# The first layer's ternary feed-forward: each quantising as four single steps between the attention's steps

### What does this kernel compute?

```python
def _act_quant(x):
    scale = 127.0 / jnp.clip(jnp.max(jnp.abs(x), axis=-1, keepdims=True), 1e-05)
    xq = jnp.clip(jnp.round(x * scale), -128.0, 127.0) / scale
    return x + jax.lax.stop_gradient(xq - x)

def _bitlinear(x, w):
    return jnp.einsum('bsi,oi->bso', _act_quant(x), _weight_quant(w))
gate = jax.nn.silu(_bitlinear(x, w_gate))     # 256 -> 1024
up = _bitlinear(x, w_up)                      # 256 -> 1024
return _bitlinear(gate * up, w_down)          # 1024 -> 256
...
x = x + _L0_attn_ref(_layernorm(x, axis=-1), L0_attn_w_attn, L0_attn_w_proj)
x = x + _L0_xattn_ref(_layernorm(x, axis=-1), ctx_768, ...)
x = x + _L0_ffn_ref(_layernorm(x, axis=-1), L0_ffn_w_gate, L0_ffn_w_up, L0_ffn_w_down)
x = x + _L1_attn_ref(_layernorm(x, axis=-1), L1_attn_W)
x = x + _L1_xattn_ref(_layernorm(x, axis=-1), ctx_768, ...)
x = x + _L1_ffn_ref(_layernorm(x, axis=-1), L1_ffn_w_gate, L1_ffn_w_up, L1_ffn_w_down)
```

### Which lines change?

The quantising of the normed tile (`b_norm`) and of the hidden tile (`b_quant`) was one step of the list each. Each is now four steps: the absolute maximum (with the norm ahead of it in `b_norm`), the three one-column operations that make the scale, the multiply and round, and the subtract and clip. The new steps have planned costs (120 and 250 each), and the planned total of the feed-forward goes from 47000 to 59000. The waits of one part for the one before are kept by number in `part_done`, and the semaphores' counts are computed from sequence and tile, since a step's name now has a part number. The core of the diff:

```diff
 def ffn0_steps(b):
     def pieces(t, stage):
         if stage == 0:
-            yield ("b_norm", b, t), 0
+            for i in range(4):
+                yield ("b_norm", b, t, i), 120
         elif stage == 1:
             yield ("b_T", b, t), 250
         elif stage in (2, 3):
             yield ("b_gate", b, t, stage - 2), 560
             yield ("b_up", b, t, stage - 2), 560
             if stage == 3:
-                yield ("b_quant", b, t), 0
+                for i in range(4):
+                    yield ("b_quant", b, t, i), 250
         elif stage == 4:
             yield ("b_hT", b, t), 750
...
     opening = FRONT0 + VALUES + EXPS + 2 * MAXIMA
-    cross0, cross1, weights0, weights1, weights_fp4, ffn0, ffn1 = 78000, 48000, 58000, 25000, 43800, 47000, 94000
+    cross0, cross1, weights0, weights1, weights_fp4, ffn0, ffn1 = 78000, 48000, 58000, 25000, 43800, 59000, 94000
...
-            def quantised(src, tmp, dst, si):
-
-                note(e.tensor_reduce(si[:, 0:1], src, op=ALU.max, axis=AX.X, apply_absolute_value=True))
-                after()
-                note(e.tensor_scalar(si[:, 0:1], si[:, 0:1], 1e-5, None, ALU.max))
-                after()
-                note(e.reciprocal(si[:, 1:2], si[:, 0:1]))
-                after()
-                note(e.tensor_scalar(si[:, 1:2], si[:, 1:2], 127.0, None, ALU.mult))
-                after()
-                note(e.tensor_scalar(tmp, src, si[:, 1:2], ROUND, ALU.mult, ALU.add))
-                after()
-                return e.tensor_scalar(dst, tmp, ROUND, 127.0, ALU.subtract, ALU.min)
-
-            def b_norm(b, t):
+            def quantised_part(i, src, tmp, dst, si):
+
+                if i == 0:
+                    note(e.tensor_reduce(si[:, 0:1], src, op=ALU.max, axis=AX.X, apply_absolute_value=True))
+                elif i == 1:
+                    note(e.tensor_scalar(si[:, 0:1], si[:, 0:1], 1e-5, None, ALU.max))
+                    after()
+                    note(e.reciprocal(si[:, 1:2], si[:, 0:1]))
+                    after()
+                    note(e.tensor_scalar(si[:, 1:2], si[:, 1:2], 127.0, None, ALU.mult))
+                elif i == 2:
+                    note(e.tensor_scalar(tmp, src, si[:, 1:2], ROUND, ALU.mult, ALU.add))
+                else:
+                    return e.tensor_scalar(dst, tmp, ROUND, 127.0, ALU.subtract, ALU.min)
+
+            def b_norm(b, t, i):
                 number, si = xn_b_uses("ffn", 0, b, t), b_sc[:, t % 4]
                 xn = xn_b[number % 2]
-                if t == 0:
-                    arena_clear(go, "ffn", 0, b)
-                xn_b_free(number)
-                note(normed(xn[:, :], b, "b", t))
-                after()
+                if i == 0:
+                    if t == 0:
+                        arena_clear(go, "ffn", 0, b)
+                    xn_b_free(number)
+                    note(normed(xn[:, :], b, "b", t))
+                    after()
+                    if t >= 4:
+                        go.wait_ge(*empty("b_down", b, t - 4))
+                else:
+                    go.wait_ge(dve_own, part_done["bx"])
+                if i < 3:
+                    quantised_part(i, xn[:, :], b_xqf, b_xq[:, t % 2], si)
+                    part_done["bx"] = own[0]
+                    return
                 if t >= 2:
                     go.wait_ge(*full("b_T", b, t - 2))
-                if t >= 4:
-                    go.wait_ge(*empty("b_down", b, t - 4))
-                quantised(xn[:, :], b_xqf, b_xq[:, t % 2], si).then_inc(b_xq_made, 1)
+                quantised_part(i, xn[:, :], b_xqf, b_xq[:, t % 2], si).then_inc(b_xq_made, 1)
...
-            def b_quant(b, t):
-                si = b_sc[:, t % 4]
-                go.wait_ge(*empty("b_up", b, t, 0))
-                go.wait_ge(*empty("b_up", b, t, 1))
+            def b_quant(b, t, i):
+                si, hid = b_sc[:, t % 4], b_hid[:, t % 2]
+                if i == 0:
+                    go.wait_ge(*empty("b_up", b, t, 0))
+                    go.wait_ge(*empty("b_up", b, t, 1))
+                else:
+                    go.wait_ge(dve_own, part_done["bh"])
+                if i < 3:
+                    quantised_part(i, hid, hid, b_hq[:, t % 2], si)
+                    part_done["bh"] = own[0]
+                    return
                 if t >= 2:
                     go.wait_ge(*full("b_hT", b, t - 2))
-                quantised(b_hid[:, t % 2], b_hid[:, t % 2], b_hq[:, t % 2], si).then_inc(b_hq_made, 1)
+                quantised_part(i, hid, hid, b_hq[:, t % 2], si).then_inc(b_hq_made, 1)
                 note(e.tensor_scalar(si[:, 5:6], si[:, 0:1], tern_scale[:, 2:3], 1.0 / 127.0, ALU.mult, ALU.mult))
+                part_done["b_out", t % 4] = own[0]
 
             def b_down(b, t):
                 bank = bank_of("b_down", b, t)
                 go.wait_ge(*full("b_down", b, t))
-                after()
+                go.wait_ge(dve_own, part_done["b_out", t % 4])
```

More of the change, by code:

```diff
@@ L1061, in b_T @@
                 bv = bank[:, 0:P].bitcast(BF16)
-                go.wait_ge(b_xq_made, nth["b_norm", b, t] + 1)
+                go.wait_ge(b_xq_made, b * NT + t + 1)
                 go.wait_ge(*free("b_T", b, t))
@@ L1080, in b_hT_ @@
                 bh = bank[:, :].bitcast(BF16)
-                go.wait_ge(b_hq_made, nth["b_quant", b, t] + 1)
+                go.wait_ge(b_hq_made, b * NT + t + 1)
                 go.wait_ge(*free("b_hT", b, t))
@@ L1487, in b_gate @@
                 if t >= 2 and half == 0:
-                    go.wait_ge(b_hq_made, nth["b_quant", b, t - 2] + 1)
+                    go.wait_ge(b_hq_made, b * NT + t - 1)
                 e.scalar_tensor_tensor(b_hid[:, t % 2, cols], b_sig[:, cols], 1.0, bank[:, :], ALU.add,
@@ L1496, in b_up @@
                 go.wait_ge(*empty("b_gate", b, t, half))
-                go.wait_ge(b_scales_made, nth["b_norm", b, t] + 1)
+                go.wait_ge(b_scales_made, b * NT + t + 1)
                 e.scalar_tensor_tensor(b_hid[:, t % 2, cols], bank[:, :], b_sc[:, t % 4, 3:4], b_hid[:, t % 2, cols],
                                        ALU.mult, ALU.mult).then_inc(vector_emptied, 1)
-            def b_quant(b, t):
-                si = b_sc[:, t % 4]
-                go.wait_ge(*empty("b_up", b, t, 0))
-                go.wait_ge(*empty("b_up", b, t, 1))
+            def b_quant(b, t, i):
[9 more added lines that the diff above has]
+                    return
                 if t >= 2:
                     go.wait_ge(*full("b_hT", b, t - 2))
-                quantised(b_hid[:, t % 2], b_hid[:, t % 2], b_hq[:, t % 2], si).then_inc(b_hq_made, 1)
+                quantised_part(i, hid, hid, b_hq[:, t % 2], si).then_inc(b_hq_made, 1)
                 note(e.tensor_scalar(si[:, 5:6], si[:, 0:1], tern_scale[:, 2:3], 1.0 / 127.0, ALU.mult, ALU.mult))
+                part_done["b_out", t % 4] = own[0]
             def b_down(b, t):
```

### What did one profiled run look like?

One profiled execution on the slowest core, in us unless ns is written; L12 is line 12 of the kernel. 1 busy time (PEld: TensorE's weight loads), 2 busy tenths in 40 slices (PEclk: granted clock), 3 DMA queues, 4 the chain that ended last, 5 costly groups with the idle time before them and its releaser, 6 DMA issues. The chain is left out here.

```text
span 3008.8 us, 43268 instructions
## 1 busy us (share of the span) xinstructions
PE 2408.8 (80%) x16030; PEld 1410.1 (47%) x16030; DVE 1944.5 (65%) x4585; ACT 1443.0 (48%) x3177; POOL 734.8 (24%) x1088
## 2 busy tenths in 40 slices
PE   4897879868789777688778877877988689879767
PEld 2444435434445433344345444544555356546545
DVE  2654576577465787565766568656756676667667
ACT  2455434434433343334545566645755566657411
POOL 0010012100012002120023332333543344446322
PEclk8998889989899897898999989987999889889889
DMA  6244321112402103311121121222121211220000
GB/s 174 61 111 93 91 77 38 29 44 44 134 18 48 45 2 72 89 32 25 45 58 29 39 54 30 46 57 40 31 49 29 66 25 44 57 52 8 26 29 15
DMA packets 95376, 154.74 MB, mean 51 GB/s; under 512 B 12062, under 2 KB 79782, under 8 KB 88542
## 3 DMA queue, kind: packets, MB, share of 16 engines
q1 hardware_dynamic: 87358, 120.85, 17.9%
q0 software_dynamic: 7808, 31.13, 3.4%
HBM read 102.92 MB, written 49.02 MB: 50 GB/s over the span
## 5 line engine op out<-in xcount | busy, mean ns | idle before, releaser
L1724 ACT ACTIVATE prob<-bank 128x512 f32<-128x512 f32 (+3 forms) x768 | 346.5, 495 | 391.5 <-PE bank L841 199.2
L1277 DVE TENSOR_REDUCE row_max<-bank 128x1 f32<-128x512 f32 (+3 forms) x768 | 385.5, 550 | 203.0 <-PE bank L824 177.9
L1763 ACT ACTIVATE prob<-prob 128x512 f32<-128x512 f32 (+3 forms) x768 | 368.0, 523 | 118.0 <-DVE prob L1328 116.3
L821 PE MATMUL bank<-SK,SQ 102*128 102x512 bf16 (+3 forms) x768 | 246.0, 359 | 97.7 <-DMA SK<-const_ones_rows 40.2
L1969 POOL TENSOR_TENSOR prob<-prob,Y 128x128 f32<-128x128 f32 x512 | 239.2, 489 | 272.1 <-ACT prob L1763 270.7
L841 PE MATMUL bank<-SQ,SK 105*128 105x512 bf16 (+3 forms) x768 | 247.9, 355 | 54.3 <-DVE row_max L1277 19.1
L1027 PE MATMUL bank<-arena 128*128 128x385 f32 (+2 forms) x640 | 256.2, 528 | 33.8 <-DMA arena<-VO_dram 21.0
L909 PE MATMUL bank<-SQ,SK 96*128 96x512 bf16 (+3 forms) x768 | 209.6, 349 | 88.0 <-DVE prob L1328 65.8
L1055 PE MATMUL bank<-arena 128*128 128x256 f32 (+1 forms) x960 | 261.5, 401 | 3.1 <-DVE arena L1422 1.4
L1328 DVE TENSOR_SCALAR prob<-bank 128x512 int32<-128x512 int32 (+3 forms) x384 | 202.5, 548 | 67.2 <-PE bank L909 65.7
L1658 ACT ACTIVATE arena<-bank 128x256 f32<-128x256 f32 (+5 forms) x260 | 131.8, 510 | 194.9 <-PE bank L758 65.9
(11 more groups left out here) (207 smaller groups left out, 4519.2 us busy)
## 6 DMA issues: line engine op xcount, KB each, us to landing
qk_dram<-qk_parts SPq DMA_DIRECT2D x128, 192.0 KB, 2.8
SQ<-qk_dram SPq DMA_DIRECT2D x32, 384.0 KB
SK<-qk_dram SPq DMA_DIRECT2D x32, 384.0 KB
SQ<-qk_dram SPq DMA_DIRECT2D x32, 256.0 KB
SK<-qk_dram SPq DMA_DIRECT2D x32, 256.0 KB
A_dram<-arena SPq DMA_DIRECT2D x48, 154.0 KB
VO_dram<-arena SPq DMA_DIRECT2D x48, 154.0 KB
arena<-fp_gu_dram POOLq DMA_DIRECT2D x4, 1408.0 KB, 6.5
```

The costliest lines, as they stand in the source:

```text
L821: mm = e.matmul(bank[:, 0:width], SQ[s][0:MAX_ROW, h, t * P:(t + 1) * P], SK[s][0:MAX_ROW, h, k0:k0 + width], start=True, stop=True)
L1277: e.reduce_max(row_max[:, h, t, half:half + 1], bank[:, 0:max_width(t, half)], AX.X).then_inc(vector_emptied, 1)
L1724: e.activation(prob[number % NPROB][:, 0:width], bank[:, 0:width], ACT.Exp).then_inc(scalar_emptied, 1)
L1763: e.activation(pr, pr, ACT.Square, bias=EPS_POW / 2, scale=0.5).then_inc(squared, 1)
```

### How long did it take before?

| | before |
|---|---|
| median of 3 runs | 3006.21 us (2999.2 to 3007.65) |
| the profiled execution, its own time | 3010.13 us |
| span of its trace | 3008.8 us |
| TensorE (PE) busy | 2408.8 us, 80% |
| TensorE weight load (PEld) busy | 1410.1 us, 47% |
| VectorE (DVE) busy | 1944.5 us, 65% |
| ScalarE (ACT) busy | 1443.0 us, 48% |
| GpSimd (POOL) busy | 734.8 us, 24% |
| granted TensorE clock, mean | 0.898 |

### Faster or slower?

Change in run time: +0.70%.

| | before | after |
|---|---|---|
| median, same chip | 3002.99 us (2999.2 to 3007.65, 4 runs) | 3024.29 us (3021.12 to 3027.42, 4 runs) |
| ratio | 1 | 1.0070, 95% interval 1.0049 to 1.0091 |
| span of the trace | 3008.8 us | 3022.3 us |

A forecast was written before the change was run, and what follows sets the result against it. The prediction took TensorE's waits for VectorE's uncut quantising blocks in four feed-forward stretches as the limit: 52 us, about half removed, so 3006 less 25 gives about 2981 us, range 2952 to 3004.

The forecast's parts named there:

- What bounds the stretch: First layer's feed-forward: TensorE idles 23% against 14% in cross-attention, as attention's emptyings stand behind VectorE's long quantising blocks.
- the block that I had shown: Quantising of a hidden tile, holding VectorE from 707.94 to 711.17 us, 3.2 us, with attention's small emptyings behind it.
- half of 52 us of waits: TensorE's waits for feed-forward VectorE work: 12.9 us per stretch, 52 us over four; about half, 26 us, was to go.
- the new planned total as a gain: Feed-forward total 47000 to 59000: up to 15% more attention work beside it (59 of 137 against 47 of 125), denser cross-attention.
- the way to the other side: Cross-attention has less to hide behind, gate products wait behind attention's steps: 3 us per stretch and phase, 3018 us; chance 0.09.

### Why was the prediction wrong?

I had forecast 2981 us, 25 us faster; measured were 3024.29 us against 3002.99, 21 us slower. The main cause is the raised planned total of the feed-forward (47000 to 59000), which moved attention's steps from beside the cross-attention to beside the feed-forward: with that total put back and everything else of the change kept, the kernel went from 1.0070 of the time before to 0.9971.

**What bounds the stretch: gain there, way not shown.** I had said that TensorE stands behind VectorE's long quantising blocks, as it idled 23% of the feed-forward stretch against 14% in cross-attention. The stretch that I had read, 637 to 763 us, held 26.5 us behind the feed-forward's end; the feed-forward itself (637 to 736.5 us) had TensorE idle for 25% and VectorE busy for 89%, so the reading of its limit stands. But behind the block that I had shown, the next on VectorE was the feed-forward's own addition to X (711.48 us) and not an emptying of attention's. With the planned total put back, the kernel took 2999.09 us against 3008.24, 0.29% less (0.16 to 0.42%). That run also shifts attention's steps within the feed-forward, which no run tested alone. At the new total, where the cut can be taken away without moving any other step, the ratio is 1.0106 without it (1.0087 to 1.0125) and 1.0070 with it (1.0049 to 1.0091). So the cut gains some 9 to 11 us where I had put 26. That it does so by TensorE's waits, as I had said, is not shown: their sum is 302 us before and 299 with the old total, and 322 us without and with the cut at the new one.

**The term that was mis-sized: half of 52 us of waits.** I had taken each block as cut by attention's steps. In the trace after the change, 17 of the 32 hidden quantisings still run uninterrupted (20 of 32 with the old total), as the attention steps between the parts (exponentials, value products, loads) often use no VectorE. And what went did not go from the sum. Over the four feed-forwards and cross-attentions, TensorE's waits for the gate product and for the last part of a quantising were 51 us, as I had it, and fell to 27 us with the old total. But all its waits only fell from 302 to 299 us, with those for attention's row maxima up from 39 to 47, for operands by DMA from 36 to 43, and for ScalarE's copies from 30 to 36.

**The step that failed: the new planned total as a gain.** I had read 59 of 137 instead of 47 of 125 of the planned cost as more attention work beside the feed-forward and denser cross-attention, a part of the improvement, and the sum had no term for what it costs. The same fractions say that cross-attention gets fewer of attention's steps (78 of 137 instead of 78 of 125), and the list has 197 instead of 214 beside the first. With the total raised and the quantising left in one block the kernel took 3040.76 us against 3008.24, 1.06% more. With the cut and the old total it was 0.29% less, with both 0.70% more.

I had named this as the way to the other side, at 3018 us, but with a chance of 0.09, and with cross-attention, left with less to hide behind, as what gets slower. In sequence 0 it did not get slower: it took 159.1 us with 197 attention steps beside it and 159.1 with 214 and the old total. With the 17 steps less, TensorE was busy for 4.7 us less (59 matmuls fewer) and idle for 4.7 us more (21.6 against 16.9), most of it for the cross-attention's own subtraction (9.2 us against 6.3) and a normalising (1.9 us against none). The feed-forward took 134.4 us with 163 steps and 112.7 with 134: 21.7 us for 29 steps. The moved work cost time where it went, and gave nothing back where it left. With the steps taken from the later weight folding instead, cross-attention had its steps back and still took 157.7 us, the feed-forward grew to 140.8 for 173 steps, the folding gave 13.0 us back, and the kernel took 3010.18 us against 3009.62 (ratio 1.0021).

Of the 21.7 us, TensorE's idle time is 8.3 (35.1 us against 26.8, length less busy time), among it a new wait of 5.1 us for attention's operands, whose load now comes later in the list, in this stretch. Its busy time is 13.4 more (99.3 against 85.9), for 69 more matmuls and a granted clock of 0.85 instead of 0.89.

**Where it lies: beside sequence 0.** With the new share of attention's steps beside sequence 0 only, the kernel took 1.0048 of the time before, with it beside sequences 1 to 3 only 0.9976, and with it nowhere 0.9971. In sequences 1 to 3 cross-attention gives back what the feed-forward takes (31 us against 30).

Why the first cross-attention gives nothing back and the others do can be read in part, though no run tested it alone. The list says which steps left. Between the first and last tile of sequence 0's cross-attention, exponentials fell from 89 to 75 and value products from 23 to 19, which VectorE has no part in, while row maxima, which VectorE empties, rose from 77 to 81. VectorE's busy time there went from 91.1 to 92.6 us. In sequence 1 the maxima fell from 83 to 75 and VectorE's busy time from 94.3 to 88.7 us, and TensorE's idle time did not rise (18.1 us with the old total, 17.0 with the new one); in sequence 2 they fell from 82 to 66. So a guess that fits is that the first stretch lost mostly steps that cost VectorE nothing.

**Is there a better share in between?** With the total moved as far the other way (35000) the kernel took 1.0029. So the old 47000 beats 12000 to either side; finer steps were not tried.

### What carries over to other kernels?

When a change to a merged schedule also retunes the budget, test the two apart: here the cut gained 0.3 to 0.4% and the budget lost 1%. The worth of moving cover is the slope of both stretches at the present point (what a step more or less does to the length of each), not their idle shares; here 29 steps more cost 21.7 us in one stretch while 17 fewer gave back nothing in the other. A block on VectorE was broken up only where steps that use VectorE stood between its parts, in 15 of 32 cases; count those before counting a gain.

### What did the runs show of the hardware?

The same list of instructions does not take the same time to a few microseconds. The kernel before, in 23 runs side by side, took 2995.66 to 3017.22 us, 0.7% apart, with a mean granted clock of 0.894 to 0.901; the five slowest had 0.894 to 0.898, the five fastest 0.898 to 0.901. Between the first cross tile and the last feed-forward tile of layer 1, where no kernel here changes anything, the kernel before and the one with the cut at the old share have the same 6649 matmuls:

```profile
1926.90:3005.40 1078.50, 881.71 (x6649) 556.54 (x6648) 720.99 (x1674) 576.92 (x1335) 444.97 (x688) 0.90 0.16 38
```

```profile
1923.50:2994.20 1070.70, 873.75 (x6649) 551.82 (x6648) 721.23 (x1674) 576.92 (x1336) 445.95 (x688) 0.91 0.16 38
```

The second took 7.8 us less, all of it in TensorE's busy time (8.0 us less), at a clock of 0.91 instead of 0.90. Only 3.4 of the 11.2 us between these two traces arise before it, where the change acts. So the 0.29% is measured, but the traces place only about 3 us of it where the change acts. Whether the rest follows from the changed timing ahead of it or from these two executions alone stays open; a difference of 8 us lies well within the 21.6 us by which runs of one kernel differ. The Trainium skill, "TensorE: Matmul & The Clock Gate", section "What's actually happening", says that the number of matmuls at the low clock differs between runs of one kernel. The mean clocks of the 23 runs above agree.

The full change and the share without the cut differ likewise: the same sum of TensorE's waits (322 us each over the four sequences), but a mean clock of 0.898 against 0.888 in the traces, where the second took 23.5 us longer (span 3022.3 us against 3045.8); the medians are 16 us apart.
